# A state-space scan in which every fourth product with C moves from VectorE to ACT and Pool

### What does this kernel compute?

```python
def s6(u, xproj_w, dt_w, dt_b, A_log, D_p):
    dt, Bm, Cm = jnp.split(u @ xproj_w.T, [DT_RANK, DT_RANK + DSTATE], axis=-1)
    dt = jax.nn.softplus(dt @ dt_w.T + dt_b)
    A = -jnp.exp(A_log)
    def step(h, inp):
        dt_t, B_t, C_t, u_t = inp
        dA = jnp.exp(dt_t[..., None] * A)
        h = dA * h + (dt_t * u_t)[..., None] * B_t[:, None, :]
        y = jnp.einsum('bdn,bn->bd', h, C_t)
        return (h, y)
    ...
    return ys.transpose(1, 0, 2) + u * D_p
```

### What does the change do?

The product of the states with C leaves VectorE in the rounds 1, 5, ..., 29. In these ACT copies C from PSUM to SBUF (after the copy of B that stands in the same turn of its loop), and Pool multiplies the states by the copy, two turns of its loop after that of the round (after the dBu of round i+3). The states and dBu get three buffers in place of two, so that dBu of round i waits for the scan of round i-3. One semaphore of an earlier stage, bias_ready, is merged into masks_ready.

```diff
-        dBu, hs, hC = scan4[:, 1], scan4[:, 2], scan4[:, 3]
+        hC = scan4[:, 3]
+        dBu_at = [scan4[:, 1, 0], scan4[:, 1, 1], scan4[:, 0, 0]]
+        c_now = scan4[:, 0, 1]
+        hs_at = [scan4[:, 2, 0], scan4[:, 2, 1], big[:, tail + 1920 + TOK:tail + 1920 + 2 * TOK]]
+        on_pool = lambda i: i % 4 == 1
+        pooled_upto = lambda i: (i + 3) // 4
...
             def sum_states(i):
-                pe.wait_ge(c_used, i + 1)
+                if on_pool(i):
+                    pe.wait_ge(c_pooled, pooled_upto(i))
+                else:
+                    pe.wait_ge(c_used, i + 1)
...
                 if i + 2 < KD * NS:
                     copy_b(i + 2)
+                if i and on_pool(i - 1):
+                    act.wait_ge(c_spread, i)
+                    if i > 4:
+                        act.wait_ge(c_pooled, pooled_upto(i - 1) - 1)
+                    nc.scalar.copy(c_now, ps[:, C_ALL:C_ALL + 2, :].rearrange("p b n -> p (b n)")).then_inc(c_used, 1)
...
+            def pool_times_c(i):
+                pool.wait_ge(scanned, 2 * i + 2)
+                pool.wait_ge(c_used, i + 1)
+                if i >= 2:
+                    pool.wait_ge(y_summed, i - 1)
+                nc.gpsimd.tensor_tensor(hC[:, i % 2, :], hs_at[i % 3], c_now, ALU.mult).then_inc(c_pooled, 1)
+
             for i in range(KD * NS):
                 pool.wait_ge(b_copied, i + 1)
                 if i < 2:
                     pool.wait_ge(dtu_ready, i + 1)
-                if i >= 2:
-                    pool.wait_ge(scanned, 2 * (i - 1))
-                nc.gpsimd.tensor_tensor(dBu[:, i % 2, :], dtu[:, i // NS, :], b_all[i % 2], ALU.mult).then_inc(b_used, 1)
+                if i >= 3:
+                    pool.wait_ge(scanned, 2 * (i - 2))
+                nc.gpsimd.tensor_tensor(dBu_at[i % 3], dtu[:, i // NS, :], b_all[i % 2], ALU.mult).then_inc(b_used, 1)
+                if i >= 3 and on_pool(i - 3):
+                    pool_times_c(i - 3)
+            pool_times_c(KD * NS - 3)
...
             def scan(i):
                 dve.wait_ge(b_used, i + 1)
-                if i >= 2:
-                    dve.wait_ge(c_used, i - 1)
+                if i >= 3 and on_pool(i - 3):
+                    dve.wait_ge(c_pooled, pooled_upto(i - 3))
+                elif i >= 3:
+                    dve.wait_ge(c_used, i - 2)
...
             def times_c(i):
+                if on_pool(i):
+                    return
```

More of the change, by code:

```diff
@@ L249, in tower @@
         scored_a, mixed_a = sem("scored_a"), sem("mixed_a")
-        masks_ready, bias_turned, bias_ready, tightened = (sem(n) for n in ("masks_ready", "bias_turned", "bias_ready", "tightened"))
+        masks_ready, bias_turned, tightened = (sem(n) for n in ("masks_ready", "bias_turned", "tightened"))
         mixed, mix_copied, mixT_copied, projected, resid_ready = (
@@ L271, in tower @@
             sem(n) for n in ("dt_filled", "dt_abs", "dt_log", "dt_relu", "dt_ready", "dtu_ready", "a_exp", "a_ready"))
+        c_pooled = sem("c_pooled")
         xd_split, b_spread, b_copied, c_spread, decay, b_used, c_used, scanned, y_summed = (
@@ L492, in attend @@
                     if m == 0 and n == 0:
-                        pe.wait_ge(bias_ready, 1)
+                        pe.wait_ge(masks_ready, 2)
                     project_k(n, w, 0, m)
@@ L894, in attend @@
                 if bias:
-                    act.wait_ge(masks_ready, 1)
-                    act.wait_ge(bias_ready, 1)
+                    act.wait_ge(masks_ready, 2)
                 for m in range(KD):
@@ L1156, in _ @@
             rstd(0, 1)
+            def pool_times_c(i):
[4 more added lines that the diff above has]
+                nc.gpsimd.tensor_tensor(hC[:, i % 2, :], hs_at[i % 3], c_now, ALU.mult).then_inc(c_pooled, 1)
+            assert on_pool(KD * NS - 3)
             for i in range(KD * NS):
@@ L1573, in _ @@
             nc.vector.tensor_tensor(qk_bias[:, 4:8].rearrange("p (m e) -> p m e", m=2), qk_bias[:, 2:4].unsqueeze(2).to_broadcast([P, 2, 2]),
-                                    kmask[:, :].unsqueeze(1).to_broadcast([P, 2, 2]), ALU.mult).then_inc(bias_ready, 1)
+                                    kmask[:, :].unsqueeze(1).to_broadcast([P, 2, 2]), ALU.mult).then_inc(masks_ready, 1)
             def finish_0(half, part_):
@@ L1656, in scan @@
                     dve.wait_ge(decay, 2 * i + half + 1)
-                    nc.vector.tensor_tensor_scan(hs[:, i % 2, tok], ps[:, DECAY + half, :], dBu[:, i % 2, tok], 0.0, ALU.mult, ALU.add).then_inc(scanned, 1)
+                    nc.vector.tensor_tensor_scan(hs_at[i % 3][:, tok], ps[:, DECAY + half, :], dBu_at[i % 3][:, tok], 0.0, ALU.mult, ALU.add).then_inc(scanned, 1)
             def times_c(i):
+                if on_pool(i):
+                    return
                 dve.wait_ge(scanned, 2 * i + 2)
@@ L1663, in times_c @@
                     dve.wait_ge(y_summed, i - 1)
-                nc.vector.tensor_tensor(hC[:, i % 2, :], hs[:, i % 2, :], ps[:, C_ALL:C_ALL + 2, :].rearrange("p b n -> p (b n)"), ALU.mult).then_inc(c_used, 1)
+                nc.vector.tensor_tensor(hC[:, i % 2, :], hs_at[i % 3], ps[:, C_ALL:C_ALL + 2, :].rearrange("p b n -> p (b n)"), ALU.mult).then_inc(c_used, 1)
             def take_y_sum(dk):
```

### Where does the old version spend its time?

How to read it: one execution, slowest core, us unless ns; L and a number is a source line. 1 busy time by engine, 2 the same in 40 slices (tenths; PEclk the granted TensorE clock), 3 DMA queues, 4 the chain that set the end, 5 groups by cost and what they waited for, 6 DMA issues and landing times. The chain is left out here.

```text
span 1001.5 us, 15226 instructions
## 1 busy us (share of the span) xinstructions
PE 849.6 (85%) x5090; PEld 520.3 (52%) x5091; DVE 481.1 (48%) x1054; ACT 340.6 (34%) x711; POOL 248.2 (25%) x213
## 2 busy tenths in 40 slices
PE   7978766699999999996857787897977399999994
PEld 4445444455666665664522232465455267766673
DVE  2673885422222222235699999126475522222224
ACT  3442211222222222220466565345322043343330
POOL 0005431111111121101066666014232112222210
PEclk9988956899999999999779999978985599999997
DMA  9406000003144244004600000000001056301004
GB/s 394 182 9 243 3 13 32 22 16 110 63 149 144 105 167 179 21 11 165 252 0 1 0 1 1 1 0 1 1 4 44 17 180 215 114 31 37 33 26 136
DMA packets 18253, 78.11 MB, mean 78 GB/s; under 512 B 2432, under 2 KB 9600, under 8 KB 12704
## 3 DMA queue, kind: packets, MB, share of 16 engines
q1 hardware_dynamic: 13792, 65.44, 17.8%
q0 software_dynamic: 4416, 12.06, 3.6%
HBM read 68.32 MB, written 9.18 MB: 77 GB/s over the span
## 5 line engine op out<-in xcount | busy, mean ns | idle before, releaser
L387 PE MATMUL ps<-big 128*128 (+1 forms) x554 | 249.4, 600 | 5.0 <-ACT big L925 3.6
L387 PE MATMUL ps<-big,fm 128*128 x736 | 166.7, 380 | 1.4 <-ACT fm L944 0.8
L387 PEld LDWEIGHTS ps<-big 128*128 128x128 f32 x554 | 102.9, 192 | 120.3 <-issue 120.3
L387 PEld LDWEIGHTS ps<-big,fm 128*128 128x128 f32 x736 | 136.3, 190 | 18.5 <-issue 1.9
L1140 POOL DMA_INDIRECT token_y<-rows,dest x46 | 45.4, 987 | 353.6 <-DVE rows L1444 353.6
L1164 POOL TENSOR_TENSOR fm<-rows,big 128x1024 f32<-128x1024 f32 x32 | 76.0, 2375 | 62.2 <-DVE fm L1657 28.6
L949 ACT ACTIVATE fm<-ps,eb_now 128x128 f32<-128x128 f32 x184 | 52.5, 369 | 113.7 <-PE ps L601 113.7
L1432 DVE TENSOR_SCALAR big<-ps 128x512 f32<-128x512 f32 x46 | 31.8, 691 | 115.9 <-PE ps L387 115.9
L937 ACT ACTIVATE big<-big 128x512 f32<-128x512 f32 x46 | 29.0, 629 | 153.2 <-DVE big L1432 153.2
L1444 DVE COPY rows<-ps 128x256 f32<-128x256 f32 x46 | 19.5, 424 | 125.7 <-PE ps L387 125.7
L1657 DVE TENSOR_TENSOR_SCAN fm<-ps,fm 128x512 f32<-128x512 f32 x64 | 74.8, 1210 | 3.5 <-ACT ps L1049 0.5
(11 more groups left out here) (227 smaller groups left out, 1153.7 us busy)
## 6 DMA issues: line engine op xcount, KB each, us to landing
big<-moe_gu SPq DMA_DIRECT2D x8, 2048.0 KB, 8.1
big<-moe_dn SPq DMA_DIRECT2D x16, 1024.0 KB, 5.1
big<-x SPq DMA_DIRECT2D x8, 1024.0 KB, 13.2
big<-moe_up SPq DMA_DIRECT2D x8, 1024.0 KB, 4.9
fm<-token_y SPq DMA_DIRECT2D x8, 512.0 KB, 5.4
l_c<-l_w SPq DMA_DIRECT2D x1, 3106.0 KB, 26.5
sorted_x<-rows SPq DMA_DIRECT2D x4, 512.0 KB, 2.9
ga_c<-ga_w SPq DMA_DIRECT2D x1, 1912.5 KB, 32.0
```

Source lines behind the costliest of these rows:

```text
L387: return nc.tensor.matmul(o, a, b, start=start, stop=stop_, **kw)
```

### How fast was the old version?

| | us |
|---|---|
| median of 3 runs | 1005.16 |
| the profiled execution, its own time | 1003.29 |
| its span in the profile | 1001.5 |
| busy over the whole span: PE / VectorE / ACT / Pool | 849.6 / 481.1 / 340.6 / 248.2 |
| L1657, scans (x64), mean 1.210 | 74.8 |
| L1164, dBu on Pool (x32), mean 2.375 | 76.0 |
| L1039, copies of B on ACT (x31), mean 1.011 | 31.4 |

### What was expected?

VectorE was taken to set the scan stage's pace; seven cycles losing 4.3 us in all, less up to 1.2 gained in the last, made about +3.2 us: 1008.4 us, likely between 1003.5 and 1011.5.

### Did it help?

New time over old: 1.009, so slower.

The kernel after took 1014.09 us (median of 4 runs, 1013.56 to 1015.76) against 1005.47 us before: a ratio of 1.009, 95% interval 1.0074 to 1.0105. It became slower by about 8.6 us where 3.2 were forecast, and the time lies above the stated range of 1003.5 to 1011.5.

What follows compares the result with a forecast made beforehand.

Steps and rivals of the forecast that it cites:

- Slower, because the product skipped on VectorE turns into a wait for ACT.: Scan p+2 waits for ACT's B copy, C copy and exponential: 3.49 us against 3.54, so the skipped 1.20 becomes waiting.
- PE waits for Pool's product, and so a cycle of four rounds loses 0.6 us.: Scan p+4 can start 11.24 us after scan p+1, against 10.62 for three rounds; seven full cycles lose 4.3 us.
- PE sums Pool's product in 1.88 us, a duration taken from rows at a clock of 1.00.: PE's sum behind Pool's product: 1.88 us, from 6.75 until about 8.63; only then are C and B spread.
- VectorE is full, and three buffers help little, since B arrives no earlier.: Scan stage: VectorE, busy 54.14 of 56.00 us, sets the pace; three buffers help little, no size given.
- The last cycle gains up to 1.2 us.: Last cycle of the scan stage: no B copy stands ahead of the C copy, so up to 1.2 us gained.
- The other side, 998.8 us by products saved.: ACT has slack, PE's wait is unfelt: two thirds of 9.6 us come off; faster by over 0.2%: chance 0.13.

### Why was the prediction partly right and mostly too small?

The main cause, outright: in the change PE, which goes through its program in order, idles up to 2.8 us in every cycle of four rounds for a product that Pool makes late. Behind that wait its granted clock fell in four of the seven cycles (0.59 in the 4 us behind one of them, so mostly the lower of its two levels, 1.2 of 2.4 GHz), so that the sum there took 2.70 to 3.45 us, and PE is now in the chain that VectorE waits for. With that wait filled by ten matmuls of zero weights and nothing else altered, the kernel took 1008.25 us instead of 1014.09: 5.8 of the 8.6 us lost are the clock (6.1 of the 12.2 that the scan stage alone lost). The rest is the order of the waits, less a gain by the buffers.

Below, p is the round whose product goes to Pool, and a cycle is four rounds from scan p+1 on.

- *Slower, because the product skipped on VectorE turns into a wait for ACT.* Right in kind. The copy of C held ACT 0.91 us ahead of the exponential that the next scan needs. The sum said 3.49 us from scan p+1 to scan p+2; the trace has 3.84 (1.22 to the copy of B, 0.90, 0.91, and 0.81 from the exponential to the scan). The first and the last term were 0.18 us too small each (the last had been taken as half the time of two exponentials), so the skip did not even break even with the old round of 3.54.
- *PE waits for Pool's product, and so a cycle of four rounds loses 0.6 us.* Right in kind, 0.82 at a clock of 1.00 (14.98 for 14.16), and nearer than its parts by luck: scan p+4 came 11.61 us after scan p+1, not 11.24, while the round behind it was 3.37 instead of 3.54. The two waits stand one behind the other: moving the sum alone gave 1018.71 us, moving the copy alone 1019.07, and both together 1004.54, the time of the kernel before.
- *PE sums Pool's product in 1.88 us, a duration taken from rows at a clock of 1.00.* This step failed, and it is the largest. The sum took 2.70 to 3.45 us in four of eight cases and 1.98 in the others; six of seven cycles ran at 0.87 to 0.90 and took 15.8 to 18.3 us. The seven cycles lost 13.3 us, where 0.82 each makes 5.7; the filling gave 6.6 of it back. The kernel before had a cycle at 0.90 too, and it took 14.22 us, 0.06 more than at 1.00: there PE had slack, and here the change had used the slack up. The Trainium skill, on its page "TensorE: Matmul & The Clock Gate", section "HAM oscillation — how this bites in real kernels", describes a loop whose waits send the clock down again and again, so that each burst of matmuls starts slow; this trace agrees in part, since behind waits of 2.67 to 2.78 us four sums ran slow and two took 1.98.
- *VectorE is full, and three buffers help little, since B arrives no earlier.* This step failed as well. Busy 54.14 of 56 us looked like a full engine, and B was not what held the scans (in the kernel before they waited for Pool's dBu once, 0.3 us): in every round the scan waited for VectorE's own product just ahead of it to free a buffer. With three buffers alone and nothing moved, the round fell from 3.54 to 3.36 us and the kernel to 997.78 us, 0.73% below before (interval 0.53 to 0.92%).
- *The last cycle gains up to 1.2 us.* It gained 0.9: from scan 30 to the end of the last product 8.06 us against 8.97.
- *The other side, 998.8 us by products saved.* It did not come, though 1004.54 us with both orders mended shows that even then the kernel stays above the 997.78 us that the buffers give alone.

Put together, by the ratios to before times 1005 us: the three buffers give 7 us (997.78 us alone); an additional copy of C's size on ACT with them takes 6 back (1003.99); the product on Pool, with PE's wait filled, costs 4 more (1008.25); the fall of the clock 6 more (1014.09). The scan stage goes the same way: 111.6, 115.3, 122.8 and 128.9 us. The third step is a difference between two kernels that also differ in VectorE's work. The stage behind the scan took 63.5 us in the change and 66.3 to 69.4 in the other kernels, and went with its granted clock: 0.99 in the change, 0.93 with the wait filled, 0.89 before. The change does not touch that stage, and why its clock differs is not shown; without these 5.3 us the miss would have been larger.

### What carries over to other kernels?

Before work is moved off the busiest engine, look whether that engine waits for itself: a scan that starts 1.28 us after the start of a product of 1.20 hides a wait that the busy share (54.14 of 56 us) does not show, and a third buffer alone took 7 us away. When work moves to a slower helper, follow each engine's program in order: the engine that waits for the helper delays all that stands behind that wait, and if it is TensorE, durations read at a clock of 1.00 may no longer hold (here 1.88 us became up to 3.45). Of two waits one behind the other, mending one can show no gain at all; change both before a theory is dropped.

### What was not expected of the hardware?

Ten matmuls of zero weights (2.32 us) in front of a wait kept TensorE's granted clock at 0.99 or 1.00 in four cycles where it had been 0.90, and adding that work made the kernel 5.8 us faster. A semaphore wait of VectorE for its own preceding product cost 0.17 us in each round (1.28 against 1.11 us from product to scan) without a row of idle time: it shows only in the distance of the starts.
